# Linear attention and a top-2 mixture of experts: a new order of work on five engines, stores on two semaphores, and warm-up matmuls

**Trace summary.** How to read it: one execution, slowest core, us unless ns; L and a number is a source line. 1 busy time by engine, 2 the same in 40 slices (tenths; PEclk the granted TensorE clock), 3 DMA queues, 4 the chain that set the end, 5 groups by cost and what they waited for, 6 DMA issues and landing times. The chain is left out here.

```text
span 391.9 us, 6439 instructions
## 1 busy us (share of the span) xinstructions
PE 325.4 (83%) x1844; PEld 218.8 (56%) x1845; DVE 187.3 (48%) x464; ACT 138.5 (35%) x245; POOL 152.4 (39%) x208
## 2 busy tenths in 40 slices
PE   0669886959995998388986949999999999999960
PEld 0346653746763676265664626666666666666630
DVE  2063545436753684535778323454444444445430
ACT  1533661533562456016231312333333333333310
POOL 1802041516182748441386653333333333333331
PEclk9996995888997999669999888999999999999996
DMA  6855341412152331320335533333333333334221
GB/s 216 263 166 152 108 145 54 136 54 80 55 161 83 104 116 43 107 79 1 84 84 120 168 99 68 56 60 57 63 58 55 55 55 55 59 66 60 34 24 22
DMA packets 29223, 34.53 MB, mean 88 GB/s; under 512 B 3600, under 2 KB 24080, under 8 KB 29200
## 3 DMA queue, kind: packets, MB, share of 16 engines
q1 hardware_dynamic: 20560, 23.61, 19.6%
q0 software_dynamic: 7280, 9.58, 14.8%
q10 hardware_dynamic: 1360, 1.06, 0.9%
HBM read 21.17 MB, written 13.05 MB: 87 GB/s over the span
## 5 line engine op out<-in xcount | busy, mean ns | idle before, releaser
L1162 PE MATMUL bank<-w_hi,stage 128*128 x624 | 159.6, 331 | 3.0 <-DVE stage L929 1.5
L1162 PE MATMUL bank<-w_lo,stage 128*128 x312 | 103.1, 330 | 0.0
L1162 PEld LDWEIGHTS bank<-w_hi,stage 128*128 128x128 f16 x624 | 61.9, 99 | 41.7 <-issue 7.6
L491 POOL DMA_INDIRECT out<-stage,xall x21 | 32.7, 1558 | 67.2 <-DVE stage L934 29.2
L924 DVE SCALAR_TENSOR_TENSOR stage<-bank,stage 128x512 f32<-128x512 f32 x39 | 27.0, 691 | 52.4 <-PE bank L1162 52.2
L716 DVE SCALAR_TENSOR_TENSOR w_lo<-stage,w_hi 128x1024 f16<-128x1024 f32 x24 | 28.9, 1213 | 32.7 <-ACT w_hi L533 32.6
L1011 PE MATMUL bank<-wcat,xT 128*128 128x256 f32 x128 | 44.5, 480 | 0.0
L636 ACT ACTIVATE stage<-bank 128x512 f16<-128x512 f32 x39 | 23.3, 597 | 59.6 <-PE bank L1176 59.6
L1162 PEld LDWEIGHTS bank<-w_lo,stage 128*128 128x128 f16 x312 | 30.9, 99 | 16.5 <-issue 0.5
L632 ACT ACTIVATE stage<-bank 128x512 f32<-128x512 f32 x39 | 23.3, 597 | 35.3 <-PE bank L1162 35.3
L929 DVE TENSOR_TENSOR stage<-bank,stage 128x512 f16<-128x512 f32 x39 | 27.0, 691 | 17.9 <-ACT stage L636 17.9
(11 more groups left out here) (162 smaller groups left out, 413.7 us busy)
## 6 DMA issues: line engine op xcount, KB each, us to landing
stage<-in_L_ffn_w_kernel SPq DMA_DIRECT2D x16, 512.0 KB, 3.6
stage<-in_L_ffn_wo_kernel SPq DMA_DIRECT2D x8, 512.0 KB, 4.0
xall<-sent SPq DMA_DIRECT2D x21, 136.0 KB, 2.1
blk<-sent SPq DMA_DIRECT2D x18, 136.0 KB, 2.1
out<-x SPq DMA_DIRECT2D x8, 256.0 KB, 3.5
xall<-in_L_attn_x SPq DMA_DIRECT2D x3, 512.0 KB, 7.7
sent<-padrows SPq DMA_DIRECT2D x9, 136.0 KB, 2.0
xall<-in_L_attn_x SPq DMA_DIRECT2D x2, 256.0 KB, 4.2
```

Of the source, the lines that this page charges most:

```text
L491: g.indirect_dma_start(out, bass.IndirectOffsetOnAxis(blk[slot][:, TOK:TOK + 1].bitcast(i32), 0), ys[slot], None, compute_op=ALU.add).then ...
L1162: mm = m.matmul(dst, l, r, start=(n == 0), stop=(n == last))
```

**Old kernel.**

| what | value |
|---|---|
| median of 3 executions | 393.66 us (390.76 to 395.39) |
| the profiled execution | 393.62 us, span 391.9 us |
| busy: TensorE, VectorE, ScalarE, GpSimd | 325.4, 187.3, 138.5, 152.4 us |
| TensorE busy and granted clock, 62 to 78 us | 16.00 us, 0.72 |
| the same, 94 to 110 us | 16.00 us, 1.00 |
| the same, 158 to 164 us | 3.88 us, 0.63 |
| the same, 164 to 172 us | 4.65 us, 0.50 |
| the same, 200 to 216 us | 11.90 us, 0.94 |
| the same, 250 to 300 us | 49.39 us, 1.00 |
| the same, 350 to 382 us | 28.36 us, 1.00 |

**Task.**

```python
x = L0_attn_x                                      # (4, 512, 256): T = 2048 tokens, E = 256
xn = layernorm(x)
q = k = elu(heads(xn @ Wqk + bqk))                 # 16 heads of 16
v, u = silu(xn @ Wv + bv), silu(xn @ Wu + bu)
kv = einsum('bhnd,bhne->bhde', k, v)               # per sequence of 512
o = u * (layernorm(einsum('bhnd,bhde->bhne', q, kv)) * ln_g + ln_b)
x = x + o @ Wo + bo
z = layernorm(x)
w, idx = top_k(z @ gate, 2); w = softmax(w)        # 8 experts
h = silu(z @ w0[e]) * (z @ w1[e])                  # MLP = 512
x = x + sum_e combine[e] * (h @ wo[e])
```

**Change tried.**

1. Weight chunks: VectorE's low halves move behind `silu_v` and, for the second and third chunk of a step, behind `times_u`, `cut_kv` and `choose`.
2. Routing: the ranks of a group are taken at the end of the same step, `complete` stands first in the next one, and the first send of group 1 goes ahead of the rest of step 7. `choose` is cut in two.
3. z: for pairs 4 to 7 ScalarE writes the normalised rows; GpSimd keeps only the scales. Pair 4's z, gate and logits move behind step 7, and the order of pairs 4 to 7 among the first blocks is new on every engine.
4. Late table: started and ended in two pieces, with a column `need` more.
5. Stores: two semaphores, even and odd blocks. A late store waits for the one two before it, and for the one just before it only if the two blocks have different experts (or are spare).
6. Start: 30 matmuls on constants; the statistics of the first pair ahead of the bias split; the loads of gamma and beta on SyncE, and VectorE's wait for them at the end of step 0.

```diff
+            for k in range(KT):                       # SyncE, ahead of load_stage(0)
+                for dst, src in ((gamma, ln_g), (beta, ln_b)):
+                    sp.dma_start(dst[:, k:k + 1], ...).then_inc(s_gb, 16)
...
             for s in range(PAIRS):                    # GpSimd
+                if s == 7:
+                    send(1, (0,))
-                if live(s - 3):
+                if 0 <= s - 3 < ZACT:
                     z_rows(s - 3)
...
-                    send(1, range(PER))
+                    send(1, (1, 2, 3))
...
+            def add_late(i, j0, twos, ys_done):
+                need = pool.value_load(need_i[0:1, bass.ds(i, 1)], min_val=16, max_val=16 * BLOCKS)
+                pool.wait_ge(s_ys, ys_done)
+                pool.wait_ge(s_added[j0 % 2], 16 * twos)
+                pool.wait_ge(s_added[1 - j0 % 2], need)
+                pool.nop(nofuse=True)
+                add_block(j0, j0 % SL)
...
+            def z_rows(c):                            # ScalarE, pairs 4 to 7
+                act.wait_ge(s_ln3, 4 * c + 4)
+                for t in range(2):
+                    r = (2 * c + t) % QR
+                    if 2 * c + t >= QR:
+                        act.wait_ge(s_sent[r], 16 * TOP)
+                    a_.activation(rows[:, r, 0:E], x2[:, c % 2, t * E:(t + 1) * E], ACT.Identity, scale=rs3[:, t:t + 1],
+                                  bias=ng3[:, t:t + 1]).then_inc(s_z, 1)
...
+            ln1_stats(0, 0)                           # VectorE, start
             dve.wait_ge(s_brow, 64)
...
-            ln1_stats(0, 0)
...
             for s in range(PAIRS):                    # VectorE
+                b = routed_in(s - 1)
+                if b is not None:
+                    complete(b)
                 if live(s - 3):
                     residual(s - 3)
                     row_stats(s - 3)
-                low(chunks_at(s, 0))
-                b = routed_in(s - 1)
-                if b is not None:
-                    complete(b)
                 if live(s - 2):
                     take_stats(s - 2)
+                if s == PAIRS - 1:
+                    early_table()
                 elu(s)
-                low(chunks_at(s, 1))
                 silu_v(s)
-                low(chunks_at(s, 2))
+                low(chunks_at(s, 0))
                 silu_u(s)
-                if live(s - 3):
+                if 0 <= s - 3 < ZACT:
                     logits(s - 3)
                 if live(s - 2):
                     times_u(s - 2)
                 if s % 2 == 1:
                     cut_kv(s // 2)
-                if s == PAIRS - 1:
-                    early_table()
...
                 b = routed_in(s)
                 if b is not None:
                     choose(b)
+                    choose_second(b)
+                low(chunks_at(s, 1))
                 if live(s + 2):
                     ln1_stats(s + 2, (s + 2) // 2 + 1)
+                low(chunks_at(s, 2))
...
+            pe.wait_ge(s_fill, 1)                     # TensorE, start
+            for n in range(WARM):
+                m.matmul(bank[7][:, 0:2 * P], ones16[:, 0:P], ones16[:], start=True, stop=True)
...
             for s in range(PAIRS):                    # TensorE
                 project_q(s)
-                b = routed_in(s - 1)
-                if b is not None:
-                    ranks(b)
-                    if b == 1:
-                        counts(b)
...
                 if live(s - 2):
                     wo_product(s - 2)
+                b = routed_in(s)
+                if b is not None:
+                    ranks(b)
+                    if b == 1:
+                        counts(b)
...
-            pe.wait_ge(s_qT, PAIRS)
-            pe.wait_ge(s_table, 1)
-            turn_rows(0, 0, 1)
             attend(6)
             attend(7)
+            turn_z(4)
+            pe.wait_ge(s_table, 1)
+            turn_rows(0, 0, 1)
+            gate_product(4)
+            turn_z(5)
+            turn_o(6)
```

More of the change, by code:

```diff
@@ L43, in linear_attention_then_top2_moe @@
     UR = 4
+    ZACT = 4
+    WARM = 30
     sent = nc.dram_tensor("sent", (SPARE + P, ROW), f32).ap()
@@ L149, in linear_attention_then_top2_moe @@
         skip = sb("skip", [P, EXPERTS], f32)
-        past = sb("past", [P, LATE, EXPERTS], f32)
-        past2 = sb("past2", [P, LATE, EXPERTS], f32)
+        xroom2 = xall[:, PER:PER + 2, :].rearrange("p t e -> p (t e)")
+        past = xroom2[:, 0:LATE * EXPERTS].rearrange("p (j e) -> p j e", e=EXPERTS)
+        past2 = xroom2[:, LATE * EXPERTS:2 * LATE * EXPERTS].rearrange("p (j e) -> p j e", e=EXPERTS)
         bexp = sb("bexp", [P, LATE], f32)
@@ L154, in linear_attention_then_top2_moe @@
         bbase = sb("bbase", [P, LATE], f32)
+        other = sb("other", [P, LATE], f32)
+        same_e = sb("same_e", [P, LATE], f32)
+        need_i = sb("need_i", [P, LATE], i32)
         bexp_i = sb("bexp_i", [P, BLOCKS], i32)
@@ L178, in linear_attention_then_top2_moe @@
         pKV = bank[4][:, 0:KT * P]
-        pPost = [bank[5 + a % 2][:, :] for a in range(PAIRS - 1)] + [bank[7][:, :]]
+        pPost = [bank[5 + a % 2][:, :] for a in range(PAIRS - 2)] + [bank[7][:, :], bank[5][:, :]]
+        pO = pPost[:PAIRS - 1] + [bank[4][:, :]]
         pR = [bank[7], bank[7], bank[6], bank[6]]
@@ L268, in linear_attention_then_top2_moe @@
         s_ys = sem("s_ys")
-        s_added = sem("s_added")
+        s_added = [sem(f"s_added{n}") for n in range(2)]
         block = ctx.enter_context(nc.Block())
-        CONST_STEPS = 16
+        CONST_STEPS = 17
         TURNS = (LATE - 1) // SL
@@ L340, in _ @@
                 reload(chunks_at(s, 0))
-                if live(s - 3):
+                if 0 <= s - 3 < 4:
                     store(s - 3)
@@ L348, in _, with freed @@
                     sp.dma_start(out[T:T + P, :], padrows[:, 0:E]).then_inc(s_spare, 16)
+            def freed(j):
+                sp.wait_ge(s_added[j % 2], 16 * ((j - SL) // 2 + 1))
             def load(j, slot):
@@ L352, in load @@
                 sp.dma_start(blk[slot], sent[bass.ds(off, P), :]).then_inc(s_blk[slot], 16)
+            store(4)
             store(5)
@@ L360, in _ @@
             store(6)
-            sp.wait_ge(s_added, 16)
+            freed(6)
             load(6, 0)
@@ L364, in _ @@
             for j in range(SL + 1, EARLY):
-                sp.wait_ge(s_added, 16 * (j - SL + 1))
+                freed(j)
                 load(j, j % SL)
@@ L377, in _ @@
                 for r in range(SL):
-                    sp.wait_ge(s_added, 16 * (SL * k + EARLY + r - SL + 1))
+                    sp.wait_ge(s_added[(EARLY + r) % 2], 16 * (SL // 2 * k + (EARLY + r - SL) // 2 + 1))
                     load(SL * k + EARLY + r, (EARLY + r) % SL)
             for j in range(LOOPED, BLOCKS):
-                sp.wait_ge(s_added, 16 * (j - SL + 1))
+                freed(j)
                 load(j, j % SL)
-            sp.wait_ge(s_added, 16 * BLOCKS)
+            for n in range(2):
+                sp.wait_ge(s_added[n], 16 * ((BLOCKS + 1 - n) // 2))
         @block.gpsimd
@@ L415, in _ @@
             ln1_scale(1)
-            for k in range(KT):
-                for dst, src in ((gamma, ln_g), (beta, ln_b)):
-                    g.dma_start(dst[:, k:k + 1], src[k * P:(k + 1) * P].rearrange("(p a) -> p a", a=1)).then_inc(s_gb, 16)
             g.iota(desc[:], [[0, PER], [-1, EXPERTS]], base=EXPERTS, channel_multiplier=0,
@@ L429, in _ @@
             g.iota(tokno[:], [[P, TILES]], base=0, channel_multiplier=1).then_inc(s_const, 1)
+            g.iota(other[:].rearrange("p (a b) -> p a b", b=2), [[16, LATE // 2], [0, 2]], base=16 * ((EARLY + 1) // 2),
+                   channel_multiplier=0, allow_small_or_imprecise_dtypes=True).then_inc(s_const, 1)
             g.memset(padrows[:], 0.0).then_inc(s_const, 1)
-            pool.wait_ge(s_const, 15)
+            pool.wait_ge(s_const, 16)
             g.iota(padrows[:, TOK:TOK + 1].bitcast(i32), [[0, 1]], base=T, channel_multiplier=1).then_inc(s_const, 1)
@@ L452, in z_rows @@
                 g.tensor_scalar(ng3[:], mv3[:, :, 0], -1.0, 1.0, ALU.mult, ALU.mult).then_inc(s_ln3, 1)
-                pool.wait_ge(s_ln3, 3 * c + 2)
+                pool.wait_ge(s_ln3, 4 * c + 2)
                 g.tensor_tensor(rs3[:], ve3[:], neghalf[:, 0:2], ALU.pow).then_inc(s_ln3, 1)
-                pool.wait_ge(s_ln3, 3 * c + 3)
+                pool.wait_ge(s_ln3, 4 * c + 3)
+                if c >= ZACT:
+                    g.tensor_tensor(ng3[:], ng3[:], rs3[:], ALU.mult).then_inc(s_ln3, 1)
+                else:
+                    pool.sem_inc(s_ln3, 1)
+            def z_rows(c):
+                row_scale(c)
                 for t in range(2):
                     r = (2 * c + t) % QR
-                    if 2 * c + t >= QR:
-                        pool.wait_ge(s_sent[r], 16 * TOP)
```

(165 more changed lines are left out.)

16 lines of the change are left out of this document (6 added, 10 removed).

**After the run.** New time over old: 0.909, so faster.

The kernel after takes 357.92 us (median of 4 runs, 354.58 to 359.32) against 393.53 us (the 393.66 us of the table above is the median of three of these four runs): a ratio of 0.909 (95% interval 0.900 to 0.917), or 35.6 us less. The profiled execution after took 354.58 us (span 352.9 us); it is the fastest of its four, so differences between the two spans come out about 3 us larger than those between the medians.

What follows compares the result with a forecast made beforehand. The prediction took TensorE and its waits to set the end of the attention half; its terms summed to 45 us, of which two thirds, 30 us, were taken, giving 364 us, range 349 to 380.

Steps and rivals of the forecast that it cites:

- the three stalls of steps 2, 3 and 5: Attention half, wo_product waiting for yT: putting the third weight chunk's subtraction behind times_u gains about 23 us.
- The price of a stall: TensorE in the attention half: a stall costs its 4.2 us and 3 to 4 more, as the engine then runs slowly.
- the wait and its slow stretch: At the front: the vv wait of 3.01 us and its slow stretch, a gain of about 5 us.
- The statistics ahead of the bias split: At the front: layer statistics ahead of the bias split save about 2 us.
- The warm-up term: At the front: the warm-up brings perhaps 2 us more.
- Step 7 and the wait for block 0: End of attention: step 7's stall and block 0's wait, 4.9 us, shrink together through earlier ranks, slots and send: about 7 us.
- the late block's wait: Wait for block 9, 5.2 us: ranks, z and table made earlier take most of it, 4 us.
- the stores at the end: End of the late loop: the last store begins some 3 us after its rows are ready; gain about 2 us.
- the third that was struck off: Whole sum cut to two thirds: chunk work must fit steps of about 13 us, and order shifts can open waits elsewhere.

**Why the prediction was right on the total, and which of its terms missed.**

The forecast was 364 us (349 to 380) from a sum of 45 us of gains of which two thirds were taken; the kernel took 357.92 us, 35.6 us less than before.

**The main cause.** VectorE's queue held the low half of a step's third weight chunk ahead of the work that TensorE's output projection waits for, while ScalarE made the high half of that chunk last in its step. In each of steps 2, 3 and 5 this stalled TensorE for 4.2 us and slowed it for some microseconds more. The stall of step 2 in the kernel before, four slow matmuls right behind it and four at full speed later:

```profile
62.00 0.37 PE L1009 MATMUL bank<-bias,ones 3*128 3x256 bf16 x1 [4.18 <-DVE yT L763]
62.30 2.07 PE L1011 MATMUL bank<-wout,yT 128*128 128x256 f32 x4
...
72.17 1.13 PE L1011 MATMUL bank<-wcat,xT 128*128 128x256 f32 x4
```

The kernel before with nothing but that low half moved behind this work took 370.57 us, 22.7 us less. The kernel after with the low halves of the second and third chunk put back ahead of it took 382.86 us, 24.9 us more. So the place of these low halves is about two thirds of the gain. The forecast said 23 us for the three stalls of steps 2, 3 and 5, and those steps fell from 67.3 to 45.5 us with the third chunk's move alone. The price of a stall, its own 4.2 us and 3 to 4 us of slow matmuls, was read rightly too (21.8 us in three steps, 7.3 each). The slow part is the clock: from 62 to 78 us TensorE was busy throughout at a mean granted clock of 0.72 before. By the Trainium skill (TensorE: Matmul & The Clock Gate, section "HAM oscillation — how this bites in real kernels") a kernel that waits for a DMA between short stretches of matmuls starts each stretch at the low clock, so that the return is paid again each time. The trace agrees, though the waits here were for VectorE: behind each wait of 4.2 us four matmuls took 2.07 or 2.08 us, and 7 to 10 us later 1.13.

**The front: the wait was a little under-sized.** VectorE waited for gamma and beta before its first step, though nothing in that step needs them. The forecast gave the wait and its slow stretch 5 us. Moving that wait on top of the chunk brought 7.5 us (370.57 to 363.02 us), but by the traces about 2 us of that is a step 1 that ran slower with the chunk alone (14.4 us) than in the kernel before (12.3). Against the kernel before, steps 0 and 1 together went from 30.8 to 24.3 us with the two moves and to 24.6 with the whole change: 6.5 and 6.2 us. The statistics ahead of the bias split were put at 2 us; the first projection starts 1.4 us earlier (13.98 to 12.56 us), held now by the transfer of the bias parts.

**The warm-up term failed.** The forecast gave the 30 matmuls "perhaps 2 more". Without them the kernel took 355.52 us, no slower than with them. They end at 6.3 us; only four transposes run between then and 12.56 us, and the projections start slow all the same.

**Step 7 and the wait for block 0.** The forecast expected them to shrink together by 7 us; they shrank by 5.1 us (28.2 to 23.1). That they hang together is shown: with the third chunk moved alone the stall of 3.3 us in step 7 went, and the wait for block 0 grew from 4.9 to 8.9 us. With the whole change, in which ranks, slots and the first send of that group come earlier, it is 1.4 us.

**The blocks were where the forecast was wrong in kind.** It gave 4 us for the late block's wait and 2 us for the stores at the end. The wait went as said, from 5.2 to 0.7 us. But the new order on GpSimd put the scales of pair 7 behind a store and four sends, and so held ScalarE's rows and TensorE's transpose of them for 7.14 us, with a granted clock of 0.50 behind it. With those scales moved ahead of the sends the kernel took 349.06 us, 8.9 us less (6.8 us between the spans). From the first expert matmul to the end the change gained only 3.7 us (220.7 to 217.0); with the scales moved it is 209.7 us, a gain of 11.0. So this wait hid a gain larger than the 6 us forecast, and what the rest of that gain comes from was not separated. The stores on two semaphores came near their 2 us in the trace: the last store lags its rows by 3.4 us before and 2.4 after, and by 5.9 in the kernel after with a single chain. In time they are within the spread: 360.36 us with one chain.

**The total.** The two moves in VectorE's queue, the third chunk and the wait for gamma and beta, brought the kernel before to 363.02 us, 30.5 of the 35.6 us. The other 5.1 us are the net of everything else, and the new order of routing, z and table was not tried by itself. Term by term, the two traces give 21.5 us in steps 2, 3 and 5 (forecast 23), 7.6 at the front (9 with the warm-up), 5.1 in step 7 (7), 3.7 in the blocks (6) and 1.0 in steps 4 and 6 (none). That is, but for rounding, the 39.0 us between the spans (35.6 between the medians), against 45. Of the third that was struck off, one reason came true, that a shift of order opens a wait elsewhere with slow matmuls behind it, but neither its place nor its size was worked out; that 30 us came near was in part luck.

**What to carry to other kernels.**

For each instruction of an in-order queue, ask which engine makes its input and how late in its own step it does so; work that nobody waits for belongs behind work that somebody does, and here one moved line was worth 22.7 of 35.6 us. A stall of TensorE is priced with the slow matmuls after it: three stalls of 4.2 us cost 21.8 us here. When several engines get a new order, follow each small producer (here four instructions of 0.2 to 0.7 us on two columns) through its queue and count the indirect DMA issues ahead of it: here four sends at about 1.27 us each, and a store.

**What the runs showed of the hardware that was not expected.**

- Thirty 256-column matmuls from 1.3 to 6.3 us made the next four transposes fast (0.63 us instead of 1.09) and nothing after the 3.39 us wait that followed. How long the first projections run slowly varies from trace to trace in any case. In four kernels with the warm-up it was 9.2, 9.3, 6.7 and 6.6 us; in four without it 9.2, 4.4, 6.6 and 4.6 us. The first two of those without it, the kernel before and the same with the third chunk moved, have the same program up to there. The Trainium skill (TensorE: Matmul & The Clock Gate, section "What's actually happening") says that the number of slow matmuls at a start differs from run to run of one kernel, and these traces agree.
- The recorded clock at a start is not to be trusted alone. Without the warm-up the stretch from 10 to 26 us shows a granted clock of 1.00 in the record, though four matmuls take 2.07 us there until 16.6 us; with it the same stretch shows 0.68. The kernel before shows 1.00 there too, with 2.08 us for four matmuls. The durations told it, not the clock column.
- An accumulating store is issued in 1.54 us, and the next in a chain begins 3.0 us after that is over, a beat of about 4.6 us. TensorE's beat per late block is the same within the reading (2.60 us of up matmuls, 1.31 us of down matmuls and the transposes: one block starts every 4.56 us), so a single chain of stores adds no wait of TensorE in the trace here and only carries its lag to the end.
